# Query and key rows in DRAM with the head as the inner index

## What was changed

The 64 query or key channels of a step lie in DRAM as (channel in head, head) and no longer as (head, channel in head). A partition's four heads of 1024 f16 values are then one run of 8 KB, where they were four runs of 2 KB; for the maxima, a partition's two heads are one run of 4 KB. For this the columns of the query and key weights are permuted on the chip by two ScalarE copies at the start of each projection, the biases are loaded in permuted order by eight loads where it was one, and the position tables go to every fourth partition.

```diff
         def qk(s, part, kind):
-            return QK[s, part, kind].rearrange("(h d) t -> d h t", h=GH)
+            return QK[s, part, kind].rearrange("(d h) t -> d h t", h=GH)

         def qk_pair(s, part, kind, r):
-            return QK[s, part, kind].rearrange("(r p d) t -> r d p t", p=2, r=2)[r]
+            return QK[s, part, kind].rearrange("(d r p) t -> r d p t", p=2, r=2)[r]
...
+        WIN = sb("wqkGiven", [CC, 2, 2 * C])
...
-        NW = 16 * (6 + (1 if first else 2))
+        NW = 16 * (13 + (1 if first else 2))
...
-            for dst, src in ((WQK, W["wqk"].rearrange("(c p) n -> p c n", p=CC)),
+            for dst, src in ((WIN, W["wqk"].rearrange("(c p) n -> p c n", p=CC)),
...
-                sp.dma_start(BQK[:, :], W["bqk"].rearrange("(m p) -> p m", p=P)).then_inc(wload, 16)
+                for r in range(2):
+                    for h in range(GH):
+                        sp.dma_start(BQK[64 * r + h:64 * r + 64:GH, :],
+                                     W["bqk"].rearrange("(m r h d) -> r h d m", r=2, h=GH, d=HD)[r, h]).then_inc(wload, 16)
...
-                            row = 64 * r + HD * h
                             with nc.allow_non_contiguous_dma(reason="a small table, once"):
-                                sp.dma_start(RT[row:row + HD, hw, :, h], W["relT"][hw]).then_inc(tload, 16)
+                                sp.dma_start(RT[64 * r + h:64 * r + 64:GH, hw, :, h], W["relT"][hw]).then_inc(tload, 16)
...
         @block.tensor
         def _(pe):
-            pe.wait_ge(wload, NW)
+            pe.wait_ge(turned, 2)
...
             act.wait_ge(wload, NW)
+            for c in range(2):
+                nc.scalar.copy(WQK[:, c, :].rearrange("p (g d h) -> p g d h", h=GH, d=HD),
+                               WIN[:, c, :].rearrange("p (g h d) -> p g d h", h=GH, d=HD)).then_inc(turned, 1)
...
         def pair(part, kind, r):
-            return self.QK[0, part, kind].rearrange("(r p d) t -> r d p t", p=2, r=2)[r]
+            return self.QK[0, part, kind].rearrange("(d r p) t -> r d p t", p=2, r=2)[r]
```

More of the change, by code:

```diff
@@ L594, in project @@
         wload = sem("wload")
+        turned = sem("turned")
         tload = sem("tload")
```

## The computation

```python
qkv = x.reshape(B, L, C) @ qkv_w + qkv_b                 # L0; L = 1024, C = 192
q, k, v = ...                                            # [B, 12, L, 16]
attn = jnp.einsum('bhqd,bhkd->bhqk', q * scale, k)
attn = (attn... + rel_h[..., :, None] + rel_w[..., None, :]).reshape(B, nh, L, L)
out = jnp.einsum('bhqk,bhkd->bhqd', softmax(attn), v)
...
q = heads(h @ Wq + bq); k = heads(h @ Wk + bk)           # L1
scores = jnp.einsum('bhqd,bhkd->bhqk', q, k) / NORM
```

## Baseline

| | us |
|---|---|
| time, median of 3 runs | 3238.24 |
| the runs, lowest to highest | 3232.71 to 3240.13 |
| span of the profiled execution | 3278.2 |
| busy in it: TensorE (PE) | 2922.2 |
| busy in it: VectorE (DVE) | 2439.8 |
| busy in it: ScalarE (ACT) | 1849.7 |
| busy in it: GpSimd (POOL) | 1061.6 |
| PE busy between 500 and 1000 us (first attention) | 478.59 |
| PE busy between 2000 and 2500 us (second attention) | 497.96 |

### Profiler output for the unedited kernel

One profiled execution on the slowest core, in us unless ns is written; L12 is line 12 of the kernel. 1 busy time (PEld: TensorE's weight loads), 2 busy tenths in 40 slices (PEclk: granted clock), 3 DMA queues, 4 the chain that ended last, 5 costly groups with the idle time before them and its releaser, 6 DMA issues. The chain is left out here.

```text
span 3278.2 us, 63755 instructions
## 1 busy us (share of the span) xinstructions
PE 2922.2 (89%) x17818; PEld 1147.0 (35%) x17818; DVE 2439.8 (74%) x4430; ACT 1849.7 (56%) x2379; POOL 1061.6 (32%) x1714
## 2 busy tenths in 40 slices
PE   5886999999999999977897999999999999871887
PEld 4664122222222222215652222222222222361666
DVE  4544899999999999933547999999999999451221
ACT  2433376667776677663440677777777777610332
POOL 0012233333333333213232333232333332155665
PEclk9776799999999999998995999999999999965777
DMA  6776554555445554433654622222222222350211
GB/s 126 219 237 184 104 103 98 100 110 107 102 101 100 111 103 100 90 61 121 206 160 98 124 72 70 72 75 75 73 76 75 70 71 63 97 89 12 58 54 35
DMA packets 222364, 327.92 MB, mean 100 GB/s; under 512 B 63820, under 2 KB 150550, under 8 KB 217650
## 3 DMA queue, kind: packets, MB, share of 16 engines
q0 software_dynamic: 79488, 202.00, 27.3%
q1 hardware_dynamic: 142772, 124.60, 14.5%
HBM read 217.71 MB, written 109.19 MB: 100 GB/s over the span
## 5 line engine op out<-in xcount | busy, mean ns | idle before, releaser
L458 ACT ACTIVATE a_probs<-a_psS 128x1024 f32<-128x1024 f32 x1536 | 1488.5, 1021 | 738.5 <-PE a_psS L371 734.0
L503 DVE TENSOR_REDUCE h_halfmax<-a_psR 128x1 f32<-128x512 f32 x1536 | 979.7, 686 | 73.5 <-PE a_psR L353 64.3
L503 DVE TENSOR_REDUCE a_halfmax<-a_psR 128x1 f32<-128x512 f32 x1536 | 984.2, 686 | 63.6 <-PE a_psR L353 54.5
L371 PE MATMUL a_psS<-a_qrows,a_krows 121*128 121x512 f16 (+1 forms) x3072 | 804.2, 383 | 44.8 <-DMA a_qrows<-relh 40.2
L382 PE MATMUL a_psO<-a_probs,a_v 128*32 128x512 f32 x6144 | 824.0, 609 | 1.2 <-ACT a_probs L458 1.2
L353 PE MATMUL a_psR<-h_kmax,h_qmax 64*128 64x512 f16 x1536 | 357.9, 405 | 40.8 <-POOL h_ident L39 40.1
L371 PEld LDWEIGHTS a_psS<-a_qrows,a_krows 121*128 121x128 f16 (+1 forms) x3072 | 241.8, 98 | 417.7 <-issue 161.5
L353 PE MATMUL a_psR<-a_kmax,a_qmax 64*128 64x512 f16 x1536 | 325.6, 393 | 1.8 <-DVE a_halfmax L503 1.4
L353 PEld LDWEIGHTS a_psR<-h_kmax,h_qmax 64*128 64x128 f16 x1536 | 81.9, 93 | 539.1 <-DVE h_halfmax L503 471.6
L353 PEld LDWEIGHTS a_psR<-a_kmax,a_qmax 64*128 64x128 f16 x1536 | 78.9, 93 | 490.4 <-DVE a_halfmax L503 460.1
L185 POOL DMA_DIRECT2D a_qrows<-qk x240 | 124.1, 517 | 264.5 <-PE a_psO L382 262.0
(11 more groups left out here) (185 smaller groups left out, 2755.2 us busy)
## 6 DMA issues: line engine op xcount, KB each, us to landing
a_qrows<-qk POOLq DMA_DIRECT2D x240, 128.0 KB, 4.2
qk<-p_half SPq DMA_DIRECT2D x96, 256.0 KB, 3.3
a_qrows<-rel POOLq DMA_DIRECT2D x96, 256.0 KB, 4.2
a_v<-v POOLq DMA_DIRECT2D x96, 256.0 KB, 3.1
a_krows<-qk POOLq DMA_DIRECT2D x168, 128.0 KB, 4.5
v<-p_v SPq DMA_DIRECT2D x36, 512.0 KB, 5.7
relh<-p_rel SPq DMA_DIRECT2D x48, 256.0 KB
attn<-a_out SPq DMA_DIRECT2D x96, 128.0 KB, 2.3
```

Of the source, the lines that this page charges most:

```text
L371: mm = nc.tensor.matmul(psS[:, (2 * n + j) % 4, :], K[buf][:, h, keys], A[buf][kt % NA][:, h, queries], start=True, stop=True)
L458: nc.scalar.activation(PT[:, blk % 2, 2 * pair:2 * pair + 2, :], psS[:, b0:b0 + 2, :], ACT.Exp, scale=scale).then_inc(exped, 1)
L503: nc.vector.tensor_reduce(mx[:, unit, half:half + 1], psR[:, slot, :], AX.X, ALU.max)\
```

## On the chip

Slower: a run takes 1.4% more time than it did.

The changed kernel takes 3280.08 us (median of 4 runs, 3277.78 to 3281.18), the kernel before 3235.47 us (median of 4, 3228.71 to 3240.13). The ratio is 1.0143, with a 95% interval of 1.0127 to 1.0159: 45 us slower.

The account below looks back on a forecast made before the run. The prediction took TensorE to lose time once a step in the first attention stage, waiting 40.2 us in total for small rel rows. Its terms: 3238 - 18 (shorter wait) + 1 (additions) = 3221 us, range 3194 to 3248 us.

Parts of the forecast that it names:

- Where the change acts: Attention stages' row loads, start of each projection, writing of rows; the gain expected at first-stage waits for small rel rows.
- a quarter of the packets drains sooner: First attention stage: if each packet has a cost, small rel rows come earlier, about half of 40 us back, 18 us.
- The way to the other side: First attention stage: small packets wait behind packets four times as long, 0.5 us in 24 steps, 12 us, near 3250 us.
- The additions: Projection starts: seven more small issues of about 0.45 us and two copies of perhaps 0.5 us, twice; hidden, 1 us allowed.
- The second attention stage is indifferent: Second attention stage: it has no such wait for small rel rows and gains nothing.

## Afterwards

### Why the prediction was wrong

Forecast were 3221 us, with a range of 3194 to 3248 us, and a gain of about half of TensorE's wait of 40 us; measured were 3280 us, 45 us slower than the kernel before.

- **Where the change acts.** The prediction placed the effect, as a gain, at one wait in each step of the first attention stage, for small rel rows (32 KB, SyncE's queue) that queue up among the row loads (128 KB, GpSimd's queue). The place was right and the sign wrong: without the small loads the changed kernel and the kernel before spend 1040.9 and 1041.5 us in this stage, with them 1131.4 and 1091.3 us (1095.9 in a second profile of the kernel before).
- **The step that failed: "a quarter of the packets drains sooner".** The prediction took it that joining four runs of 2 KB to one of 8 KB leaves a quarter of the packets, and that these clear the engines earlier. Neither half was so. The packets fell to a half, not to a quarter, as two runs of 2 KB had already travelled as one packet of 4 KB. And they drain no sooner: while the row loads run, a packet takes 1.1 to 1.2 us in place of 0.5 to 0.6 us, and GpSimd's queue holds an engine for 462 us of the stage either way. The two landing times that the prediction compared, 4.5 us for 128 KB in short runs and 5.1 us for 256 KB in 8 KB runs, are of loads to 16 and to 32 partitions; they do not isolate the length of a run.
- **The way to the other side had the mechanism, at about a third of its size.** It said that a small packet has to wait behind packets four times as long, 0.5 us in each of 24 steps, 12 us, which gave 3250 us, already above the range's end of 3248. The packets were twice as long. The first packet of the small load came 2.8 us after its issue before, and 4.1 us after it now (medians of 23 waits), and TensorE's wait for these rows rose from 40.2 to 56.4 us. That is 16 us and near the term. Not foreseen was the second part: behind these longer waits the granted clock fell more often, for 75 us of the stage in 16 stretches, where it had been 14 to 24 us in 4 to 7. In one step TensorE waited 2.69 us, then ran for 6.3 us at 0.50 (1.2 GHz) and did 22 products, where the kernel before waited 1.64 us, kept 1.00 (2.4 GHz) and did 38. Over the stage the same 6269 products kept TensorE busy for 1069.7 us in place of 1044.7 (1049.9 in the second profile). So 15 to 16 us more idle time and 20 to 25 us of slower products make the 36 to 40 us of the stage.
- **The additions were not all hidden.** The prediction let seven more small issues and two copies at each projection disappear under TensorE's waits for normalised input and for attention output, and allowed 1 us. The first wait is 13.9 us in both kernels. The second is 25.6 us in the changed kernel, 26.1 us in it with the runs cut to 2 KB and 26.2 us in it without the small loads; in four profiles with the weights as before it is 21.6 to 22.3 us. That is about 4 us more: the loads of the attention output are released only when all weights and biases have landed, and the bias loads now take 5.1 us to issue where they took 0.4. A wait is no room for an addition that delays what ends it. With the order of the channels, the turned weights and the bias loads kept, and only the runs cut to 2 KB, the kernel took 3239.0 us against 3235.7 us for the kernel before measured beside it, 1 to 10 us more by the interval.
- **The second attention stage is indifferent, as said**: 1043.8 us before, 1041.9 us after. It has the longer runs, but no small loads. What is left of the 45 us, once 36 to 40 for the first attention stage and 4 for the second projection are taken off, is within what two profiles of one kernel differ by.

The main cause, then: runs of 8 KB make DMA packets of 8 KB, which the engines don't finish sooner for their bytes, and behind which the small loads that TensorE needs next come about 1.3 us later; that wait costs the time directly and lets TensorE's clock fall besides. With nothing put back but the short runs, by unused values behind each row, the kernel went from 3280.1 to 3239.0 us.

The Trainium skill, in "DMA: Bandwidth & Descriptors", section "SWDGE vs HWDGE vs iDMA", calls a packet the boundary at which a DMA engine changes between its queues, and gives at most 4096 B as the preferred size. The traces agree on the direction: the packets were 4 KB before and 8 KB after, and the other queue's first packet came about 1.3 us later. How many packets stood ahead of the small load on its engine no view here counts, so the way by which a longer packet delays it is argued; that it does is shown. The same page, in "Specifications", asks 512 B or more of a transfer for the full rate; with 462 us of engine time for 92.08 MB in either cut, these traces see no gain above 2 KB either. "TensorE: Matmul & The Clock Gate", section "HAM oscillation — how this bites in real kernels", tells of a DMA wait after which the next products start at the low clock; here it is the 0.50 behind the 2.69 us wait. The waits in its example are longer than any of the 23 here.

Open is what decides, step by step, whether the clock falls: of the 23 waits for small rel rows in the changed kernel, fifteen were followed at once by slower score products and eight were not, and waits of 2.46 and 2.49 us stand in both sets.

### What to carry to other kernels

Longer runs help only where runs are what the engines spend their time on: compare the queue's share of the engines times the window, for the same bytes, before joining runs that are already 2 KB. Where bulk loads share the engines with small, urgent ones, try the bulk loads in short packets, as 64 unused values behind each row did here (3280.1 to 3239.0 us); issuing them when no urgent load is due may help too, which no run here tried. And a wait of TensorE that grows is to be priced with the clock behind it: here each microsecond of added idle time brought 1.3 to 1.7 us of slower products (19.9 / 15.6 and 25.0 / 15.1, against the two profiles of before). An addition that seems to lie under a wait of TensorE costs time when it delays what ends that wait: the split bias loads did, by about 4 us.

### What the runs showed of the hardware that was not expected

- The row loads to 16 partitions move at the same pace however they are cut: 128 KB as 16 packets of 8 KB at 1.2 us each, one on each of 16 engines, is about 109 GB/s (an estimate from a window of 2 us in which 25 such packets made up a share of 94.2%), and the nine loads of three blocks keep the engines busy (there, and with 109.3% in such a window of the kernel before).
- Two runs of 2 KB go as one packet of 4 KB: the packets of the stage fell by 3312 of 55385 when four such runs became one of 8 KB, and rose to 55385 again when unused values parted the runs.
- The 288 small loads of 32 KB cost the unchanged kernel 58 us: 3177.7 us without them, 3235.7 us with them. In the stage it is 50 to 54 us, of which TensorE's wait is 40; the rest goes with the clock, which stays at 1.00 without them.
